# High parts of the first two tiles in two rounds, and the second batch's rows normalised on POOL with their transposes after two scores

## The chip, the cores and the metric

The kernel runs on one core of a Trainium2 chip. The metric is device time in microseconds (us) of one execution, given as the median of several. The engines of the core run their own instruction streams and meet at semaphores: PE (TensorE), DVE (VectorE), ACT (ScalarE), POOL (GpSimd), and SP, which here only issues DMAs.

## The reference

The input is x of shape (2, 128, 16, 16): two batches of 128 channels and 256 pixels. The steps, cut to what matters here:

```python
x = x + conv_ssm(_gn(x))                  # group norm, a scan with data-dependent decay
t = x.reshape(2, 128, 256).transpose(0, 2, 1)       # 256 tokens of 128 features per batch
t = t + attention(_ln_t(t))               # 8 heads of 16, softmax with a recency bias
t = t + ffn(_ln_t(t))                     # comparisons, a shift, one-hot writes
# _ln_t: (t - mean) / sqrt(var + 1e-5) over the 128 features
# attention: qkv = t @ w_qkv.T ; softmax(q k^T / 4 + bias) v ; @ w_out.T + b_out
```

The change lies between the end of the scan and the first attention scores: in the layer norm of the tokens, the product with w_qkv, and the form in which q and k are prepared.

## The kernel before

**Tiling.** A batch has two tiles of 128 tokens, four in all: t = 0, 1 belong to batch 0 and t = 2, 3 to batch 1. Within a batch the kernel works by groups of four heads, g = 0 to 3 (two groups for each batch), and by heads h = 0 to 15.

**From tokens to stacks.** `t1` holds the tokens by row. `by_channel(b)` transposes two tiles on PE into `xtT_ps`, and ACT copies them to `xtT`; the program of each engine has a function of this name (ACT line 403, PE line 864). For batch 0 the transposes take `t1` itself, since the mean is already taken out of the centred weights and the scale `trs` is applied later, as q, k and v leave PSUM. For batch 1 DVE's `norm_tokens(1)` (line 604) first writes normalised rows `xt`, and the transposes wait for them. `qkv(t)` (PE line 874) multiplies a tile with the 384 columns of the weights into bank 2 + t.

q and k are held as sums of fp16 numbers: a high part and a low part. `parts[:, t, o, h, slot, :]` has four slots for each head, o = 0 for q and o = 1 for k. q holds high, high, low, low in the slots 0 to 3, and k holds high, low, high, low, so that one product over 64 rows yields all four cross products. `high_parts(t)` (ACT line 409) fills both high slots of q in one instruction and both of k in another. `low_parts(t)` (DVE line 619) writes slot 3 of q and k from the PSUM value and slot 0. `second_lows(t)` (POOL line 295) copies these to the remaining slot (2 for q, 1 for k) and counts `s_dup`.

`transpose_stacks(g)` (PE line 889) waits for `s_dup` of both tiles of its batch and transposes eight 128x128 blocks into one PSUM bank. The lower 64 rows belong to even heads and are copied to SBUF by ACT (`even_stacks`), the upper 64 to odd heads and are copied by DVE (`odd_stacks`). Group 0 is copied in two halves each, so that the first two heads can start early. `scores_by_query(h)` (PE line 915) makes a head's scores, two matmuls into bank 0 or 1, and DVE's `largest(h)` (line 719) takes the row maxima. After four heads these maxima, split in two fp16 numbers (`mparts`), are transposed by `shift_rows(g)` and become extra rows of the stacks. `scores_by_key(h)` then makes the shifted scores that ACT exponentiates.

**Order of work.** Nothing is scheduled by a planner. Each engine's stream is written out by hand, and an engine executes it strictly in order, so an instruction that waits holds back all behind it. Around the change the streams are:

```python
# PE:   by_channel(0); qkv(0); qkv(1); 5 warm matmuls; by_channel(1); transpose_stacks(0), (1);
#       scores_by_query(0), (1); qkv(2); qkv(3); scores_by_query(2); 2 warm; scores_by_query(3); transpose_wout; ...
# ACT:  by_channel(0); trs of batch 0; high_parts(0), (1); trs of batch 1; by_channel(1);
#       even_stacks(0), (1); high_parts(2); v_part(0), (1); high_parts(3); woutT; v_part(2), (3); ...
# DVE:  low_parts(0), (1); norm_tokens(1); odd_stacks(0); largest(0), (1); odd_stacks(1); largest(2);
#       low_parts(2); largest(3); low_parts(3); largest(4); odd_shifts(0); ...
# POOL: memsets of stacks and mparts; second_lows(0), (1); qmk; wout_pad; small tables; t1b; second_lows(2), (3); ...
```

The warm matmuls (`keep_warm`, line 799) multiply zeros and their result is not used. `qmk` is the distance table that `scores_by_key` adds, `wout_pad` the padded output weights, and `t1b` the tokens plus output bias, needed by the residual at the far end. All waiting instructions involved are on POOL, PE, ACT and DVE; SP issues three loads at the start and two stores at the end, and ACT issues its parameter loads at the start.

## Time and profile before

| what | value |
|---|---|
| median of 2 runs | 55.79 us (55.79 to 55.8) |
| the profiled execution's own time | 55.7 us |
| its span from first to last instruction | 54.0 us |
| outside the span | 1.7 us |
| PE busy | 42.2 us, 78% |
| DVE busy | 41.6 us, 77% |
| ACT busy | 29.1 us, 54% |
| POOL busy | 19.5 us, 36% |

The span is that of one execution taken by the hardware profiler. No engine is busy throughout; two are busy for about three quarters of the span. Busy shares are averages over stages with different limits, so the question for one change is which wait ends last in its stage. The warm matmuls count as PE's busy time. Moments in the trace are microseconds from the start of the span, and an instruction's duration includes its latency, so that two successive instructions of an engine can overlap in the rows.

### The profile page before, as it was taken

The page shows a single profiled execution, that of the slowest core. Times are in us where ns is not written, and L with a number is a line of the kernel's source. Part 1 is how long each engine was busy: PE and PEld are TensorE (multiplying, and loading weights), DVE is VectorE, ACT ScalarE, POOL GpSimd, SP SyncE. Part 2 cuts the span into 40 slices and gives each one's busy share as a digit, 9 for nine tenths or more (in the row PEclk, how much of TensorE's full clock was granted, in tenths as well). Part 3 has the DMA queues.
Part 4 walks back from the last instruction along what each step waited for, and adds up shares of the span by engine and source line. Part 5 has one row for each costly group of instructions (what it writes and reads, how often), then busy time and mean ns, then how long its engine had stood idle before and what let it go on. Part 6 is the DMA issues. An engine that isn't in the chain of part 4 may idle for free.

```text
span 54.0 us, 1021 instructions
## 1 busy us (share of the span) xinstructions
PE 42.2 (78%) x317; PEld 26.6 (49%) x317; DVE 41.6 (77%) x140; ACT 29.1 (54%) x65; POOL 19.5 (36%) x51
## 2 busy tenths in 40 slices
PE   0999999699984899359958978997792997994410
PEld 0332689384523665039823855694760456632300
DVE  2799769479857589999799999988558996749620
ACT  4500673767490999557995198088298060066010
POOL 4788350399998989420000040130000800021000
PEclk9999996569999999999999999999999999999995
DMA  0291100000000000000000000000000000002002
GB/s 0 95 284 18 28 21 0 0 0 0 0 0 6 0 0 0 0 0 12 0 0 0 0 0 0 0 12 0 0 6 0 0 0 0 0 0 97 6 0 97
DMA packets 1565, 0.92 MB, mean 17 GB/s; under 512 B 404, under 2 KB 1560, under 8 KB 1560
## 3 DMA queue, kind: packets, MB, share of 16 engines
q1 hardware_dynamic: 1104, 0.79, 4.5%
q10 hardware_dynamic: 456, 0.08, 0.7%
q8 instruction: 2, 0.03, 0.3%
q14 instruction: 3, 0.02, 0.2%
HBM read 0.60 MB, written 0.26 MB: 16 GB/s over the span
## 4 chain that ended last, share of the span: by engine, by line
PE 40%; DVE 36%; ACT 10%; issue 7%; POOL 1%; DVEq 0%; ACTq 0%
PE ps L799 9%; DVE negmax L725 6%; PE ps L979 4%; ACT probs L476 4%; PE ps L960 4%; PE ps L929 3%; PE ps L995 3%; PE ps L901 3%; PE ps L962 3%; DVE stacks L641 3%; PE ps L848 2%; DVE above L686 2%; PE ps L825 2%; DVE oT L666 2%; DVE fst L677 2%
## 5 line engine op out<-in xcount | busy, mean ns | idle before, releaser
L799 PE MATMUL ps<-warm 128*128 128x512 bf16 x35 | 11.0, 450 | 1.3 <-DVE warm L521 1.3
L725 DVE TENSOR_REDUCE negmax<-ps 128x2 f32<-128x512 f32 x16 | 10.7, 675 | 0.7 <-PE ps L929 0.6
L476 ACT ACTIVATE probs<-ps 128x1024 f32<-128x1024 f32 x8 | 8.0, 1021 | 3.6 <-PE ps L962 3.5
L331 POOL TENSOR_TENSOR on<-pvq,rsum 128x256 f32<-128x256 f32 x3 | 1.9, 623 | 16.8 <-DVE rsum L656 16.8
L960 PE MATMUL ps<-stacks 128*128 128x256 f16 x32 | 7.0, 273 | 0.7 <-ACT stacks L454 0.7
L962 PE MATMUL ps<-qmk,ident 128*128 128x256 f16 (+1 forms) x32 | 6.6, 246 | 0.0
L799 PEld LDWEIGHTS ps<-warm 128*128 128x128 bf16 x35 | 3.6, 110 | 5.8 <-issue 2.6
L929 PE MATMUL ps<-stacks 128*128 128x256 f16 x32 | 6.0, 273 | 0.5 <-DVE negmax L725 0.3
L979 PE MATMUL ps<-probs,v_aug 128*32 128x256 f32 x64 | 4.3, 384 | 1.3 <-ACT probs L476 1.1
L960 PEld LDWEIGHTS ps<-stacks 128*128 128x128 f16 x32 | 3.1, 98 | 1.2 <-ACT stacks L454 0.8
L929 PEld LDWEIGHTS ps<-stacks 128*128 128x128 f16 x32 | 2.4, 97 | 2.4 <-issue 1.6
L979 PEld LDWEIGHTS ps<-probs,v_aug 128*32 128x32 f32 x64 | 1.8, 109 | 3.1 <-issue 2.0
L962 PEld LDWEIGHTS ps<-qmk,ident 128*128 128x128 f16 x32 | 3.1, 98 | 0.2
L450 ACT COPY stacks<-ps 64x1024 f16<-64x1024 f16 x3 | 3.0, 1007 | 0.3 <-PE ps L901 0.3
L879 PE MATMUL ps<-wT,xtT 128*128 128x384 f32 x8 | 3.0, 496 | 0.1
L470 ACT ACTIVATE t<-t,neg_fm,one_frs 128x128 f32<-128x128 f32 x4 | 1.8, 486 | 2.3 <-POOL neg_fm L340 2.3
L461 ACT ACTIVATE fln<-fmv 128x2 f32<-128x2 f32 x2 | 0.4, 204 | 4.3 <-DVE fmv L679 4.3
L995 PE MATMUL ps<-woutT,oT 128*128 128x128 f32 x16 | 2.4, 285 | 0.3 <-DVE oT L666 0.3
L943 PE MATMUL ps<-ident,mparts 128*128 128x128 f16 x8 | 1.1, 224 | 1.9 <-DVE mparts L733 1.9
L901 PE MATMUL ps<-ident,parts 128*128 128x128 f16 x32 | 2.3, 219 | 0.3 <-POOL parts L300 0.3
L454 ACT COPY stacks<-ps 64x512 f16<-64x512 f16 x4 | 2.3, 582 | 0.3 <-PE ps L943 0.2
L995 PEld LDWEIGHTS ps<-woutT,oT 128*128 128x128 f32 x16 | 2.1, 191 | 0.6 <-DVE oT L666 0.5
(151 smaller groups left out, 91.8 us busy)
## 6 DMA issues: line engine op xcount, KB each, us to landing
x_sb<-in_x_dram SPq DMA_DIRECT2D x1, 256.0 KB, 2.9
out_dram<-y_sb SPq DMA_DIRECT2D x2, 128.0 KB, 1.7
wqkv_sb<-in_L_attn_w_qkv_dram SPq DMA_DIRECT2D x1, 192.0 KB, 3.0
wout_sb<-in_L_attn_w_out_dram SPq DMA_DIRECT2D x1, 64.0 KB, 3.1
bout_bc<-in_L_attn_b_out_dram ACTq DMA_DIRECT2D x1, 64.0 KB, 4.0
params<-in_L_conv_ln_w_dram ACTq DMA_DIRECT2D x1, 1.0 KB
params<-in_L_conv_ln_b_dram ACTq DMA_DIRECT2D x1, 1.0 KB
params<-in_L_conv_dt_w_dram ACTq DMA_DIRECT2D x1, 0.5 KB
```

Of the source, the lines that this page charges most:

```text
L450: act.copy(group_stacks(g, 0)[0:P // 2], stacks_ps[g][0:P // 2]).then_inc(s_even, 1)
L454: act.copy(qT.rearrange("p (a e) t -> p a e t", e=2)[P // 2:P, 2 * (g % 2):2 * (g % 2) + 2, 0, HW * (g // 2):HW * (g // 2 + 1)], mT_ps[P / ...
L476: act.activation(probs[:, 2 * c:2 * c + 2, :, :].rearrange("p h k q -> p (h k q)"), s2_ps[c % 2].rearrange("p a n -> p (a n)"), ACT.Exp, s ...
L725: dve.tensor_reduce(negmax[:, g, :, quadrant], s1_ps[h % 2].rearrange("p (q k) -> p q k", q=HALVES), AX_X, ALU.max, negate=True).then_inc( ...
L799: pe.matmul(ps[:, bank, :], warm[:, 0:P], warm[:], start=True, stop=True)
L879: pe.matmul(qkv_ps[:, t, 0:3 * P], xtT[:, P * t:P * (t + 1)], wT[:, 0:3, :].rearrange("p k h -> p (k h)"), start=True, stop=True).then_inc ...
L901: last = pe.transpose(stacks_ps[g][:, o, a, P * t:P * (t + 1)], parts[:, 2 * b + t, o, h:h + 2, :, :] .rearrange("p h i d -> p (h i d)"), ...
L929: last = pe.matmul(s1_ps[h % 2][:, HW * t:HW * (t + 1)], qT[:, e, HW * b + P * t:HW * b + P * (t + 1)], kT[:, e, HW * b:HW * (b + 1)], sta ...
L960: pe.matmul(dst, kT[:, e, HW * b + P * t:HW * b + P * (t + 1)], qT[:, e, HW * b:HW * (b + 1)], start=True, stop=False)
L962: last = pe.matmul(dst[:, P * t:HW], ident16[:], qmk[:, 0:HW - P * t], start=False, stop=True)
L979: last = pe.matmul(pv_ps[g][VW * j:VW * (j + 1), :], v_aug[:, 2 * b + t, HG * (g % 2) + j, :], probs[:, HG * g + j, t, :], start=(t == 0), ...
L995: last = pe.matmul(proj_ps[b][:, t, :], oT[:, 2 * b + g, P * t:P * (t + 1)], woutT[:, g, :], start=(g == 0), stop=(g == 1))
```

## The change

Five things change. (1) ACT's high parts of tiles 0 and 1: the first round writes slot 0 of q and k together, one instruction for each tile, and counts `s_hi0`. A second round, `second_highs(t)`, copies slot 0 to the other high slot, again one instruction for each tile, from SBUF, and counts `s_hi1`. Both tiles have their first round before either has its second. (2) DVE's low parts of these tiles wait for `s_hi0` only, and `transpose_stacks` also waits for `s_hi1`. (3) `norm_tokens(1)` leaves DVE; POOL writes the same rows with `tensor_scalar`, behind `second_lows(1)`. (4) `by_channel(1)` on PE moves from before `transpose_stacks(0)` to behind `scores_by_query(1)`, and on ACT from before `even_stacks(0)` to behind it. Its PSUM destination moves from bank 1 to bank 5, which `qkv(3)` writes later. (5) On POOL, `wout_pad` comes before `qmk`, and `second_lows(2)` and `(3)` come before `t1b`. No DMA is added, removed or moved.

```diff
@@ -161,7 +161,7 @@
         xcT_ps = ps[:, 2:6:2, 0:HW]
         z_ps = [ps[:, 3, HW + D * b:HW + D * (b + 1)] for b in range(B)]
         kb_ps = ps[:, 5, HW:HW + D]
-        xtT_ps = ps[:, 0:2, 0:HW]
+        xtT_ps = ps[:, 0:6:5, 0:HW]
         qkv_ps = ps[:, 2:6, :]
         stacks_ps = [ps[:, bank, :].bitcast(F16).rearrange("p (o a t) -> p o a t", o=2, a=2) for bank in (6, 7, 6, 6)]
         s1_ps = [ps[:, 0, :], ps[:, 1, :]]
@@ -195,6 +195,7 @@
         s_xtTp, s_xtT, s_qkv = sem("xtT_done"), sem("xtT_ready"), sem("qkv_done")
         s_hi, s_v, s_lo = sem("hi_ready"), sem("v_ready"), sem("lo_ready")
         s_dup = sem("lo_copied")
+        s_hi0, s_hi1 = sem("first_highs"), sem("second_highs")
         s_stacks, s_even, s_odd = sem("stacks_done"), sem("even_stacks"), sem("odd_stacks")
         s_even0, s_odd0 = sem("first_even_stacks"), sem("first_odd_stacks")
         s_s1, s_max, s_mp, s_mT = sem("s1_done"), sem("max_ready"), sem("mparts_ready"), sem("mT_done")
@@ -303,14 +304,20 @@
 
             second_lows(0)
             second_lows(1)
+            pool.wait_ge(s_trs, 2)
+            for t in tiles(1):
+                pool.tensor_scalar(xt[:, t, :], t1[:, t, :], tmv[:, t, 0:1], trs[:, t:t + 1],
+                                   ALU.subtract, ALU.mult).then_inc(s_xt, 1)
             pool.wait_ge(s_dup, 2)
-            link(pool.iota(qmk[:], pattern=[[1, HW]], base=0, channel_multiplier=-1,
-                           allow_small_or_imprecise_dtypes=True))
-            link(pool.tensor_scalar(qmk[:], qmk[:], 0.0, 0.0, ALU.max, ALU.add), s=s_consts)
+            pool.wait_ge(s_xt, 2)
             link(pool.memset(wout_pad[:], 0.0))
             pool.wait_ge(s_wout, 16)
             pool.tensor_copy(wout_pad[:].rearrange("p g j w -> p (g j) w")[:, :, 0:HD],
                              wout_sb[:].rearrange("p (h d) -> p h d", d=HD)).then_inc(s_wpad, 1)
+            pool.wait_ge(s_wpad, 1)
+            link(pool.iota(qmk[:], pattern=[[1, HW]], base=0, channel_multiplier=-1,
+                           allow_small_or_imprecise_dtypes=True))
+            link(pool.tensor_scalar(qmk[:], qmk[:], 0.0, 0.0, ALU.max, ALU.add), s=s_consts)
             link(pool.iota(iota_i[:], pattern=[[1, D]], base=0, channel_multiplier=0,
                       allow_small_or_imprecise_dtypes=True), s=s_consts)
             link(pool.iota(index_less_16[:], pattern=[[1, D]], base=-D, channel_multiplier=0,
@@ -318,13 +325,13 @@
 
             pool.memset(eq2[:], 0.0).then_inc(s_eqz, 1)
 
+            second_lows(2)
+            second_lows(3)
             pool.wait_ge(s_bout, 16)
             for b in range(B):
                 pool.wait_ge(s_t1, b + 1)
                 for t in tiles(b):
                     pool.tensor_tensor(t1b[:, t, :], t1[:, t, :], bout_bc[:], ALU.add).then_inc(s_t1b, 1)
-            second_lows(2)
-            second_lows(3)
 
             for g in range(NG - 1):
                 pool.wait_ge(s_rsum, g + 1)
@@ -409,13 +416,18 @@
             def high_parts(t):
                 act.wait_ge(s_qkv, t + 1)
                 if t < HALVES:
-                    act.activation(parts[:, t, 0, :, 0:2, :], twice(qkv_ps[:, t, 0:P]), ACT.Identity,
-                                   scale=trs[:, t:t + 1]).then_inc(s_hi, 1)
-                    act.activation(parts[:, t, 1, :, 0:4:2, :], twice(qkv_ps[:, t, P:2 * P]), ACT.Identity,
-                                   scale=trs[:, t:t + 1]).then_inc(s_hi, 1)
+                    act.activation(parts[:, t, :, :, 0, :].rearrange("p o h d -> p (o h) d"),
+                                   qkv_ps[:, t, 0:2 * P].rearrange("p (g d) -> p g d", d=HD), ACT.Identity,
+                                   scale=trs[:, t:t + 1]).then_inc(s_hi0, 1)
                     return
                 act.copy(parts[:, t, 0, :, 0:2, :], twice(qkv_ps[:, t, 0:P])).then_inc(s_hi, 1)
                 act.copy(parts[:, t, 1, :, 0:4:2, :], twice(qkv_ps[:, t, P:2 * P])).then_inc(s_hi, 1)
+
+            def second_highs(t):
+                act.wait_ge(s_hi0, t + 1)
+                slot = parts[:, t, 0, :, 1, :]
+                both = bass.AP(slot.tensor, slot.offset, [slot.ap[0], [HEADS * 4 * HD + HD, 2], [4 * HD, HEADS], [1, HD]])
+                act.copy(both, parts[:, t, :, :, 0, :]).then_inc(s_hi1, 1)
 
             by_channel(0)
             for b in range(B):
@@ -427,6 +439,8 @@
                     act.wait_ge(s_trs, 1)
                     high_parts(0)
                     high_parts(1)
+                    second_highs(0)
+                    second_highs(1)
 
 
             def v_part(t):
@@ -477,8 +491,8 @@
                                s2_ps[c % 2].rearrange("p a n -> p (a n)"), ACT.Exp, scale=DECAY)\
                    .then_inc(s_exp, 1)
 
+            even_stacks(0)
             by_channel(1)
-            even_stacks(0)
             even_stacks(1)
             high_parts(2)
             v_part(0)
@@ -601,14 +615,6 @@
                     dve.wait_ge(s_tst, t + 1)
                     dve.bn_aggr(tmv[:, t, :], tst[:, t, :]).then_inc(s_tmv, 1)
 
-            def norm_tokens(b):
-                dve.wait_ge(s_trs, b + 1)
-                dve.wait_ge(s_tmv, 2 * b + 2)
-                for t in tiles(b):
-                    dve.scalar_tensor_tensor(xt[:, t, :], t1[:, t, :], tmv[:, t, 0:1],
-                                             trs[:, t:t + 1].broadcast_to([P, C]), ALU.subtract, ALU.mult)\
-                       .then_inc(s_xt, 1)
-
             scan(0)
             add_y0(0)
             aggregate(0)
@@ -617,8 +623,8 @@
             aggregate(1)
 
             def low_parts(t):
-                dve.wait_ge(s_hi, 2 * t + 2)
                 if t < HALVES:
+                    dve.wait_ge(s_hi0, t + 1)
                     dve.wait_ge(s_trs, 1)
                     dve.scalar_tensor_tensor(parts[:, t, :, :, 3, :].rearrange("p o h d -> p (o h) d"),
                                              qkv_ps[:, t, 0:2 * P].rearrange("p (g d) -> p g d", d=HD),
@@ -626,6 +632,7 @@
                                              parts[:, t, :, :, 0, :].rearrange("p o h d -> p (o h) d"),
                                              ALU.mult, ALU.subtract).then_inc(s_lo, 1)
                     return
+                dve.wait_ge(s_hi, 2 * (t - HALVES) + 2)
                 dve.tensor_tensor(parts[:, t, :, :, 3, :],
                                   qkv_ps[:, t, 0:2 * P].rearrange("p (o h d) -> p o h d", o=2, d=HD),
                                   parts[:, t, :, :, 0, :], ALU.subtract).then_inc(s_lo, 1)
@@ -735,7 +742,6 @@
 
             low_parts(0)
             low_parts(1)
-            norm_tokens(1)
             odd_stacks(0)
             largest(0)
             largest(1)
@@ -884,13 +890,13 @@
             qkv(0)
             qkv(1)
             keep_warm(WARM_SCAN, 7)
-            by_channel(1)
             pe.wait_ge(s_consts, 1)
 
             def transpose_stacks(g):
 
                 b = g // 2
                 pe.wait_ge(s_dup, HALVES * (b + 1))
+                pe.wait_ge(s_hi1, HALVES)
                 if g >= 2:
                     pe.wait_ge(s_even0 if g == 2 else s_even, 2)
                     pe.wait_ge(s_odd0 if g == 2 else s_odd, 2)
@@ -1030,6 +1036,7 @@
             transpose_stacks(1)
             scores_by_query(0)
             scores_by_query(1)
+            by_channel(1)
             qkv(2)
             qkv(3)
             scores_by_query(2)
```

## Rows read from the trace of the kernel before

**Rows 1.** The page of the profile: the span, and the TensorE clock in 40 slices.
```profile
span 54.0 us, 1021 instructions
...
PEclk9999996569999999999999999999999999999995
```

**Rows 2.** Chain of waits, 13.4 to 24.7 us: start, us, engine, tile and line.
```profile
14.42 0.47 ACT parts L412
...
15.62 0.37 ACT parts L414
...
16.42 0.76 DVE xt L608 x2
...
17.22 0.33 PE ps L871
17.55 0.46 PE ps L901 x8
...
18.03 0.59 ACT stacks L447
...
18.66 0.41 PE ps L929 x2
...
19.09 1.29 DVE negmax L725 x2
...
20.42 0.69 DVE stacks L641
...
21.14 0.37 DVE negmax L725
...
24.05 0.62 PE ps L901 x8
```

**Rows 3.** Timeline of POOL, 12 to 24.6 us: start, us, line, operation, shapes.
```profile
15.55 0.53 POOL L302 MEMSET mparts<- 128x512 f32 x1
16.15 0.88 POOL L300 COPY parts<-parts 128x256 f16<-128x256 f16 x2
...
17.54 1.09 POOL L309 TENSOR_SCALAR qmk<-qmk 128x256 f16<-128x256 f16 x1
```

**Rows 4.** Timeline of POOL at 16.6 us, and both operations by line (min/median/max ns).
```profile
16.57 0.46 POOL L300 COPY parts<-parts 128x256 f16<-128x256 f16 x1
...
L300 POOL COPY parts<-parts x4: 397/400/458, 16.1 to 23.6; 128x256 f16<-128x256 f16 x4
...
L608 DVE SCALAR_TENSOR_TENSOR xt<-t,tmv,trs x2: 343/414/484, 16.4 to 16.7; 128x128 f32<-128x128 f32 x2
```

**Rows 5.** Timeline of PE, 14 to 24.6 us.
```profile
13.83 1.13 PE L879 MATMUL ps<-wT,xtT 128*128 128x384 f32 x3
14.80 1.24 PE L799 MATMUL ps<-warm 128*128 128x512 bf16 x5
...
18.66 0.61 PE L929 MATMUL ps<-stacks 128*128 128x256 f16 x4 [0.23 <-ACT stacks L447]
19.11 1.46 PE L879 MATMUL ps<-wT,xtT 128*128 128x384 f32 x4
20.40 0.38 PE L929 MATMUL ps<-stacks 128*128 128x256 f16 x2
```

**Rows 6.** Timeline, 12.45 to 13.0 us: batch 0's transposes and their copy.
```profile
12.49 0.38 PE L871 MATMUL ps<-ident,t 128*128 128x128 f32 x2
...
12.91 0.38 ACT L406 COPY xtT<-ps 128x256 f32<-128x256 f32 x1
```

**Rows 7.** Groups by line and form: a POOL, an ACT and a DVE operation.
```profile
L277 POOL TENSOR_SCALAR diag<-ident,rs 128x128 f32<-128x128 f32 x2 | 0.8, 394 | 1.0 <-ACT rs L374 1.0
...
L380 ACT ACTIVATE y<-x_sb,neg_ms,one_s 128x256 f32<-128x256 f32 x2 | 1.2, 592 | 0.2 <-DVE neg_ms L551 0.2
...
L623 DVE SCALAR_TENSOR_TENSOR parts<-ps,trs,parts 128x256 f16<-128x256 f32 x2 | 1.0, 484 | 0.6 <-ACT parts L414 0.6
```

**Rows 8.** Busy time by stretch, 22 to 23 us; the clock stands after POOL's column.
```profile
22.00:23.00 1.00, 0.36 (x2) 0.08 (x2) 0.95 (x3) 0.34 (x2) 0.40 (x1) 1.00 0.00 0
```

## Prediction

> **What bounds the kernel now.** I read the page first, to see that no engine is full and that the clock of TensorE is at its high level in all of the slices that the change touches [rows 1]. The stretch that the change touches is short, so the second view is the chain of waits from 13.4 to 24.7 us. It goes from ACT's four high-part instructions to DVE's normalised rows, then PE's transposes of these rows (17.22, 0.33) and, in PE's order behind them, the eight stack transposes (17.55, 0.46); ACT's first half of the even stacks at 18.03, the scores at 18.66, two maxima at 19.09, a stack copy, and the third maximum at 21.14 [rows 2]. Two things should be seen. The stack transposes are held by the transposes of batch 1, which they don't need. And from 19.09 on DVE runs with hardly a gap: 19.09 + 1.29 = 20.38, then 20.42 + 0.69 = 21.11, then 21.14.
>
> Third, the timelines of POOL and PE, for what stands just behind the chain. POOL's own queue reaches `second_lows(0)` at 16.15, after a memset that ends at 15.55 + 0.53 = 16.08, and both copies end at 17.03 [rows 3]. So the chain through DVE's rows leads POOL's arrival by very little. On PE, the four matmuls of `qkv(2)` and `qkv(3)` start at 19.11 and `scores_by_query(2)` follows them at 20.40, 1.29 later; its two matmuls end at 20.78 [rows 5], while DVE takes them at 21.14. That is a slack of 0.34 us (with 0.02 for the release), and it is the only one.
>
> **High parts in two rounds.** `qkv(0)` releases ACT at 14.42, and an instruction of this kind takes 0.47 [rows 2]. `qkv(1)` ends at 13.83 + 1.13 = 14.96 [rows 5]; so the second tile's first round runs from 14.99 to 15.46. DVE's low parts take 0.48 each [rows 7], and so end at about 15.4 and 15.96, the second against 16.5 before. That saves nothing on POOL, whose memset ends at 16.08 in any case: `second_lows(0)` still starts at 16.15. The second round is a copy from SBUF, of which the trace has no row; it lies between 0.37 (an ACT high-part step from PSUM [rows 2]) and 0.59 (ACT reading 256 columns from SBUF with scale and bias [rows 7]). I take 0.5, nearer to the row with the SBUF source. Two of them behind 15.46 end at 16.2 to 16.65; the cover is POOL's last copy at 17.0, and past that every excess would be paid. The batch-1 scale `trs`, two small instructions behind them, is then ready by about 17.0 at the latest, when POOL first asks. Cost: nothing; gain by itself: nothing.
>
> **Rows leave DVE.** 0.76 us of DVE work goes [rows 2], but DVE then waits for the stacks until 17.7, so the saving is idle time. A smaller effect is real. POOL's second copy takes 0.46 where its shortest takes 0.40, and DVE's row operation 0.48 where its other takes 0.34, and these two overlap [rows 4]. With DVE's gone, POOL's copies end at 16.57 + 0.40 = 16.97, not 17.03. The Trainium skill, page "SBUF — State Buffer", section "Who interferes with whom", says that a DVE instruction with two SBUF inputs contends with a GpSimd instruction that reads SBUF; by that rule the pair here slows, and the trace agrees in sign, with 0.06 for POOL and 0.14 for DVE. Without it the sum below would be 0.06 larger.
>
> **Stack transposes.** Nothing now stands before them on PE, so they start 0.05 after POOL, at 17.02. The same eight for group 2 take 0.62 [rows 2], so they end at 17.64, and with 0.04 for the release ACT and DVE start at 17.68, where they started at 18.03. Gain at this point: 0.35. The scores follow at 18.66 - 0.35 = 18.31, the two maxima at 18.74 to 20.03, and DVE's stack copy ends at 20.76.
>
> **Transposes of batch 1 behind the scores.** Before, these and their copy were done by 17.95 and hidden. Now PE, ACT and PE again stand in line. The four matmuls of the first two scores take 0.45 to the next start (18.66 to 19.11 [rows 5]), so the row transposes start at 18.76. The pair of batch 0 started at 12.49, its copy on ACT at 12.91, 0.42 later, and took 0.38 [rows 6]. Hence the copy runs from 19.18 to 19.56, and with 0.05 to PE `qkv(2)` starts at 19.61 where it started at 19.11: 0.50 later. `scores_by_query(2)` stands behind both `qkv`, 1.29 later: 20.90. Its 0.38 and 0.02 for the release bring DVE's third maximum to 21.30 where it was 21.14. The lead of 0.35 is gone, the slack of 0.34 is used up, and the path is 0.16 late. DVE idles from 20.76 to 21.30.
>
> The rows themselves: POOL has `tensor_scalar` on 128x128 at 0.39 [rows 7] and, at the upper end, 1.09 for one of 256 columns in place [rows 3]. I take 0.45 to 0.55 each, since the 0.39 row has the same shape but one scalar operand from SBUF, and 1.09 is for twice the columns; then they are done at 17.9 to 18.1, ahead of PE's 18.76, and cost nothing. At 1.09 each they end at 16.99 + 2.2 = 19.2, the second transpose starts at 19.24, and its copy at 19.6, not 19.18: 0.42 more.
>
> **Behind it.** ACT: `by_channel(1)` waits at 18.74 or so until 19.18, and behind it `even_stacks(1)` starts at about 19.45 where it did at 18.99; it ends near 20.45. `scores_by_query(4)` needs it only after the third maximum, at about 22. `high_parts(2)` comes at 20.5 and `high_parts(3)` ends near 22.2, against low parts on DVE at 21.9 and 23.3, which need the tile 2 and tile 3 high parts. All of it is hidden; the closest, tile 3, has about one us. POOL: two row operations, about 1 us, are added before the tables, and 1.69 of `t1b` moves behind `second_lows(3)`; the tables end near 21.1 where `second_lows(2)` waits for DVE until past 22.3, and the residual wants `t1b` at 37, so that order costs nothing and gains nothing. SP and the DMAs have no part. From 21.14 on the old chain is DVE, POOL and the stack transposes at 24.05 [rows 2] without slack, so the 0.16 goes through to the end.
>
> **The sum.** At the start of `qkv(2)`: the lead of 0.35 against a new hand-over of 0.42 + 0.38 + 0.05 = 0.85 leaves +0.50. At DVE's third maximum: +0.50 less the slack of 0.34 leaves +0.16, and nothing behind it adds or absorbs. The profiled execution took 55.7, so the new one should take 55.86. The median of the runs shown is 0.09 above that execution, so the prediction is 55.95, rounded to 56.0.
>
> **Rivals.**
> - The lead is kept. If `scores_by_query(2)` were not held by the new round trip, DVE's lead of 0.35 at the first scores would reach the end: 55.79 - 0.35 = 55.4. For it speaks that DVE is the near-full engine after 19.09; against it that PE's order puts `qkv(2)` and `qkv(3)` before these scores, and that their 1.29 is measured. Partial forms (a shorter hand-over) lie between 55.5 and 55.9.
> - POOL's rows are late. From 0.9 us each on, the second row is ready after PE asks. At 1.09 the time is 55.95 + 0.42 = 56.4. For it: `L309` at 1.09; against: `L277` at 0.39 on the same shape.
> - The clock falls. PE's wide matmuls now pause from 16.04 (13.83's successors end at 14.80 + 1.24) to the `qkv` at 19.61, where it was 19.11, and PE idles for 1.0 us in one piece. From the point where the granted clock drops to 1.2 GHz in this stretch, the two `qkv` (1.29) and the scores before and after them (0.45, 0.38) take twice as long: up to +2.1, so 57.5 to 58.1, slower by over 2%. The clock did drop once, in slices 7 to 9 after a run of small matmuls [rows 1]. Against it, between 22 and 23 us PE was busy for 0.36 only and the clock stayed at 1.00, that is 2.4 GHz [rows 8].
>
> **Chances.** The forecast, 55.8 to 56.2, has 0.58; the lead kept in whole or in part, 55.3 to 55.8, 0.18; late rows or another new hand-over, 56.2 to 56.6, 0.15; the clock, 0.06; several delays together that come to over 2%, 0.01; something unforeseen that gains over 2%, 0.02. Two per cent, about what a measurement of this kernel can tell from no change, is 1.1 us: slower means 56.9 or more, faster 54.7 or less. Only the clock and the several delays reach the first, 0.06 + 0.01. So faster 0.02, same 0.91, slower 0.07. The range takes the forecast and most of both neighbours: 55.5 to 56.4.
>
> **What would show it.** `second_lows(0)` still starts near 16.15, which shows POOL as the new bound; stack transposes near 17.0; ACT's first stack copy near 17.7; POOL's rows done before 18.7; ACT's `xtT` copy near 19.2; `qkv(2)` near 19.6; the third maximum near 21.3 with DVE idle before it, released by PE; the stack transposes of group 2 near 24.2. I am wrong if that last moment is at or before 24.05, if POOL's low copies start early, or if the clock row shows a new dip after 17 us.

## The result and the profile after

The changed kernel takes 56.38 us (median of 20 runs, 55.97 to 57.27) against 55.81 us for the kernel before (19 runs). The ratio is 1.0088, 95% interval [1.0056, 1.012]. A second set of the same kernel gave 56.18 against 55.82 us, ratio 1.0051 [1.0017, 1.0085]. The medians are over all executions; each ratio compares only the faster group of executions of either kernel. By the ratios the change costs 0.3 to 0.5 us, well inside 2%. The prediction was 56.0, range 55.5 to 56.4.

One thing must be known before the profiles are compared. Ahead of the edit, where all kernels here have the same instructions, TensorE's clock falls to 1.2 GHz for a stretch whose place differs between executions, and with it `qkv(0)` starts at 13.2 to 14.5 us. The clock rows of two profiles of the changed kernel, the first and the second, show it (40 slices of the span, 9 is the high level of 2.4 GHz, 5 the low one; the kernel before is in [rows 1]):

```profile
span 55.0 us, 1024 instructions
...
PEclk9999999755999999999999999999999999999998
```

```profile
span 54.3 us, 1024 instructions
...
PEclk9999985599999999999999999999999999999965
```

In the first profile `qkv(0)` starts at 14.43 us, in the second at 13.37, beside 13.44 in the kernel before. The late stretch falls on matmuls that nothing hides, the early one largely on matmuls ahead of a wait of PE for ACT: eight of them (L838) took 2.07 us in the second profile instead of 1.16, and the matmuls behind that wait (L854) still started at 10.33, against 10.56. The same three matmuls, first in the first profile, then in the second:

```profile
12.33 0.85 PE L866 MATMUL ps<-ident,wc 128*128 128x128 f32 x3
```

```profile
11.60 0.49 PE L866 MATMUL ps<-ident,wc 128*128 128x128 f32 x3
```

The first one's extra 1.0 us of span against the kernel before is therefore no effect of the stage that was edited. Both kernels have such executions. Each execution has its mean granted clock on record, and the profiles show what it goes with: 0.947 to 0.959 with an early low stretch, 0.965 to 0.967 with a late one, 0.989 or more, at a time under 56.5 us, with none. Sorted by it, the mean times are (number of executions in brackets; the kernel before from the three later sets, the changed one from its two):

| low stretch | before | changed |
|---|---|---|
| early | 55.62 us (17) | 56.05 us (12) |
| none | 55.73 us (26) | 56.31 us (5) |
| late | 56.69 us (8) | 56.70 us (2) |

So the change costs 0.4 us in the first case, 0.6 in the second and nothing in the third, of which only two executions of the changed kernel are on record. Both kernels also have executions of 56.9 to 57.4 us, of which neither has a profile; their means agree within 0.1 us. The two ratios above differ because their sets hold these cases in different shares.

The second profile is the one to lay beside [rows 2]. Its chain of waits from 16 to 24.6 us (start, us, engine, tile and line; L301, L877, L885, L907, L935 and L732 are L300, L871, L879, L901, L929 and L725 of before):

```profile
15.59 0.54 POOL mparts L303
...
16.18 0.75 POOL parts L301 x2
...
17.02 0.62 PE ps L907 x8
...
17.67 0.59 ACT stacks L461
...
18.30 0.61 PE ps L935 x4
18.91 0.23 PE ps L877 x2
...
19.17 0.38 ACT xtT L413
...
19.68 1.53 PE ps L885 x4
21.21 0.23 PE ps L935 x2
...
21.47 0.69 DVE negmax L732
22.16 0.34 DVE parts L636
```

The chain now comes through POOL's memset, as forecast, and reaches the first stack copies at 17.67 where it was at 18.03 [rows 2]. Then, where it ran through DVE's maxima, it runs through PE's transposes of batch 1, ACT's copy and both `qkv`. DVE's timeline shows the cost as a gap (start, us, line, operation; in brackets the idle time before it and who ended it):

```profile
18.73 1.29 DVE L732 TENSOR_REDUCE negmax<-ps 128x2 f32<-128x512 f32 x2 [0.29 <-PE ps L935]
20.06 0.69 DVE L648 COPY stacks<-ps 64x1024 f16<-64x1024 f16 x1
21.47 0.69 DVE L732 TENSOR_REDUCE negmax<-ps 128x2 f32<-128x512 f32 x1 [0.72 <-PE ps L935]
```

The third maximum waits 0.72 us for PE; before, it followed the copy at once (21.11, 21.14). The chain reaches group 2's stack transposes at 24.37 instead of 24.05, and the span ends at 54.3 instead of 54.0.

The table gives the same moments in us, one profile for each row. "First copy" is POOL's `second_lows(0)`; the third maximum and group 2's transposes are given from there, which takes out most of what the stage ahead does.

| kernel | qkv(0) | first copy | stack transposes | third maximum | group 2 | span |
|---|---|---|---|---|---|---|
| before | 13.44 | 16.15 | +1.23 | +4.99 | +7.90 | 54.0 |
| before, second profile | 13.23 | 16.04 | +1.16 | +4.92 | +7.82 | 53.8 |
| changed, first | 14.43 | 16.55 | +1.00 | +5.45 | +8.35 | 55.0 |
| changed, second | 13.37 | 16.18 | +0.84 | +5.29 | +8.19 | 54.3 |
| e1, third scores first | 13.32 | 16.38 | +0.83 | +4.59 | +7.71 | 54.0 |
| e2, rows on DVE | 14.52 | 16.64 | +1.00 | +5.45 | +8.34 | 55.0 |
| e2 again | 13.31 | 16.38 | +1.05 | +5.50 | +8.39 | 54.7 |
| e3, two rounds only | 14.31 | 16.41 | +1.73 | +5.49 | +8.39 | 54.8 |
| e4, interleaved | 13.35 | 16.41 | +0.84 | +4.60 | +7.50 | 54.0 |
| e5, transposes between | 13.30 | 16.37 | +1.06 | +4.96 | +7.86 | 54.2 |
| e6, memset late | 13.31 | 15.79 | +0.84 | +5.29 | +8.19 | 54.0 |
| e8, memset late in before | 14.41 | 16.89 | +1.47 | +5.23 | +8.13 | 55.0 |
| e9, high parts as before | 14.38 | 17.30 | +1.19 | +5.64 | +8.54 | 55.6 |
| e7, e4 and e6 | 13.28 | 15.50 | +0.90 | +4.65 | +7.71 | 53.2 |

From group 2's transposes to the end of the span it is 29.8 to 30.1 us in every row: nothing behind the stage absorbs or adds more than 0.3 us. (With `qkv(0)` late, as in the first profile after and those of e2, e3, e8 and e9, the copies wait for DVE's low parts, so the first copy is no clean origin there.)

### The profile page after: what moved, and what is told of

The parts are those of the page before. It is cut to its first block, busy times and chain, and to the rows that moved or that the text cites. A ratio compares the mean times of both kernels' runs of the same rounds, so it can differ in the third digit from the quotient of the medians.

```text
span 55.0 us, 1024 instructions
## 1 busy us (share of the span) xinstructions
PE 42.7 (78%) x317; PEld 27.4 (50%) x317; DVE 40.9 (74%) x138; ACT 29.2 (53%) x65; POOL 21.1 (38%) x53
## 4 chain that ended last, share of the span: by engine, by line
PE 46%; DVE 30%; ACT 9%; issue 7%; POOL 2%; DVEq 0%; ACTq 0%; POOLq 0%
PE ps L805 10%; PE ps L885 6%; PE ps L935 4%; PE ps L985 4%; ACT probs L490 4%; PE ps L966 4%; PE ps L907 3%; PE ps L1001 3%; PE ps L968 3%; DVE negmax L732 3%; POOL parts L301 2%; PE ps L854 2%; DVE above L693 2%; PE ps L831 2%; PE ps L820 2%
## 5 line engine op out<-in xcount | busy, mean ns | idle before, releaser
L732 DVE TENSOR_REDUCE negmax<-ps 128x2 f32<-128x512 f32 x16 | 10.7, 674 | 1.5 <-PE ps L935 1.4
L935 PE MATMUL ps<-stacks 128*128 128x256 f16 x32 | 6.0, 273 | 0.2 <-ACT stacks L461 0.2
L885 PE MATMUL ps<-wT,xtT 128*128 128x384 f32 x8 | 3.1, 505 | 0.7 <-ACT xtT L413 0.6
L935 PEld LDWEIGHTS ps<-stacks 128*128 128x128 f16 x32 | 2.4, 97 | 2.1 <-issue 1.3
L907 PE MATMUL ps<-ident,parts 128*128 128x128 f16 x32 | 2.3, 219 | 0.8 <-POOL parts L301 0.8
L907 PEld LDWEIGHTS ps<-ident,parts 128*128 128x128 f16 x32 | 1.8, 97 | 1.7 <-issue 1.2
```

The lines of the kernel that those rows point to most:

```text
L732: dve.tensor_reduce(negmax[:, g, :, quadrant], s1_ps[h % 2].rearrange("p (q k) -> p q k", q=HALVES), AX_X, ALU.max, negate=True).then_inc( ...
L885: pe.matmul(qkv_ps[:, t, 0:3 * P], xtT[:, P * t:P * (t + 1)], wT[:, 0:3, :].rearrange("p k h -> p (k h)"), start=True, stop=True).then_inc ...
L907: last = pe.transpose(stacks_ps[g][:, o, a, P * t:P * (t + 1)], parts[:, 2 * b + t, o, h:h + 2, :, :] .rearrange("p h i d -> p (h i d)"), ...
L935: last = pe.matmul(s1_ps[h % 2][:, HW * t:HW * (t + 1)], qT[:, e, HW * b + P * t:HW * b + P * (t + 1)], kT[:, e, HW * b:HW * (b + 1)], sta ...
```

## The experiments

**The changed kernel again**, for the second profile used above.

> The changed kernel once more, for a second profile. Two theories of the 0.5 us that it lost. Hand-over: the transposes of batch 1 with their copy now stand in line before qkv(2); counted from the start of qkv(0), the third maximum comes about 0.16 us later than in the kernel before when the stage before runs as it did there (7.70 us after qkv(0) before, so about 7.85). Clock: the stretch at 1.2 GHz, which lay at 8.3 to 11.6 us before and at 10.4 to 13.8 us in the first profile after, lies late by accident and delays qkv(0) itself by up to 1 us; then another profile may show it early, with a span near 54.3 and qkv(0) near 13.5. Both can be true: I expect a span of 54.2 to 54.7 and a ratio of 1.003 to 1.012.

Both theories were borne out: span 54.3 with the low clock early and `qkv(0)` at 13.37; and the third maximum 8.10 us after `qkv(0)` (7.70 before), 0.25 more than the 7.85 that I expected. Ratio 1.0051 [1.0017, 1.0085].

**e1: the third scores ahead of both qkv.**

```diff
             by_channel(1)
+            scores_by_query(2)
             qkv(2)
             qkv(3)
-            scores_by_query(2)
             keep_warm(WARM_MAX, 6)
             scores_by_query(3)
```

> The changed kernel with scores_by_query(2) moved ahead of qkv(2) and qkv(3) on PE, into the gap in which PE waits for ACT's copy. Hand-over theory: DVE's third maximum follows its stack copy without a gap, 0.5 us earlier than in the changed kernel; the fourth scores, still behind both qkv, then hold the fourth maximum, so of this some 0.2 to 0.3 us is left at the stack transposes of group 2. Time 0.2 to 0.3 us under the changed kernel. Rival (late rows on POOL): these scores go ahead of nothing, the rows still end at about 18.6 to 19.1, and qkv(2) starts no earlier; gain under 0.1. Clock theory: no gain beyond what the place of the low clock does by chance.

Measured 55.68 us, ratio to before 0.998 [0.9958, 1.0003], against 1.0051 for the changed kernel in the same set. One reordering gives back the whole loss. DVE's timeline:

```profile
20.24 0.69 DVE L648 COPY stacks<-ps 64x1024 f16<-64x1024 f16 x1
20.97 0.69 DVE L732 TENSOR_REDUCE negmax<-ps 128x2 f32<-128x512 f32 x1
21.58 0.41 DVE L636 TENSOR_TENSOR parts<-ps,parts 128x256 f16<-128x256 f32 x1
22.12 0.69 DVE L732 TENSOR_REDUCE negmax<-ps 128x2 f32<-128x512 f32 x1
```

The gap of 0.72 is gone; the third maximum is at +4.59 instead of +5.29. Of these 0.70, 0.48 is left at group 2's transposes (+7.71), where I expected 0.2 to 0.3. The fourth maximum starts at 22.12, 0.54 after the low parts began, where it takes 0.34 if nothing holds it (e4, below), since its scores still stand behind both `qkv`. The hand-over theory holds. Late rows on POOL as the cause are excluded by e2 (below): with the rows on DVE, ready long before PE asks, the third maximum still comes 4.45 us after the stack transposes, as in the changed kernel (5.50 less 1.05, and 5.29 less 0.84).

**e4: interleaved.**

```diff
             by_channel(1)
+            scores_by_query(2)
             qkv(2)
+            scores_by_query(3)
             qkv(3)
-            scores_by_query(2)
             keep_warm(WARM_MAX, 6)
-            scores_by_query(3)
```

> The changed kernel with PE's order scores 2, qkv(2), scores 3, qkv(3), two warm matmuls behind the transposes of batch 1. Hand-over theory: the third scores fill the gap of the hand-over and the fourth are held by one qkv instead of two, so DVE's maxima run without a gap, and the stack transposes of group 2 come about 7.5 us after POOL's first low copy (8.19 in the changed kernel, 7.90 in the kernel before, 7.71 with the third scores alone ahead). Time 0.2 us under the variant with the third scores alone, 55.4 to 55.5. Rival: DVE's low parts of tile 3 wait for ACT's high parts, since qkv(3) is later; then nothing is gained over that variant.

Group 2 comes at +7.50, as expected. The fourth maximum now starts with no gap behind the low parts:

```profile
21.01 0.69 DVE L732 TENSOR_REDUCE negmax<-ps 128x2 f32<-128x512 f32 x1
21.61 0.41 DVE L636 TENSOR_TENSOR parts<-ps,parts 128x256 f16<-128x256 f32 x1
21.95 0.68 DVE L732 TENSOR_REDUCE negmax<-ps 128x2 f32<-128x512 f32 x1
```

In time it was 55.71 us where I expected 55.4 to 55.5, ratio 0.9967 [0.9923, 1.0011]: under 1 at the centre, but not apart from e1 or from the kernel before. The three executions with an early low stretch took 55.14 to 55.45 us, 0.4 us less than such executions of the kernel before in this set (55.63); that is about the lead of 0.35, kept. The 0.2 us over e1 is shown by the profile.

**e2: rows back on DVE**, in two sets.

```diff
-            pool.wait_ge(s_trs, 2)
-            for t in tiles(1):
-                pool.tensor_scalar(xt[:, t, :], t1[:, t, :], tmv[:, t, 0:1], trs[:, t:t + 1],
-                                   ALU.subtract, ALU.mult).then_inc(s_xt, 1)
             pool.wait_ge(s_dup, 2)
-            pool.wait_ge(s_xt, 2)
...
             low_parts(1)
+            norm_tokens(1)
             odd_stacks(0)
```

> The changed kernel with the rows of batch 1 normalised on DVE again (norm_tokens(1) behind low_parts(1)), all else as changed: the transposes still stand behind the first two scores. Hand-over theory: the rows are ready by 17.2 instead of about 18.7, but PE asks for them only at about 18.8; time within 0.1 us of the changed kernel, with POOL's second copy 0.06 longer because DVE's rows run beside it. Late-rows theory: PE waits for the second row in the changed kernel; this one is 0.2 to 0.5 us faster.

> The changed kernel with the rows on DVE once more. Its time in the first run was 0.4 us above the changed kernel, while its profile shows qkv(0) 1.1 us later, ahead of the edit, and the same distances behind it. If the place of the low TensorE clock ahead of the stage made that difference, qkv(0) near 13.4 goes with 8.2 us from POOL's first low copy to group 2's transposes and a time of 56.0 to 56.2. If the rows on DVE cost it, the time is 56.4 or more and the distance over 8.3 with qkv(0) near 13.4.

Ratios 1.0156 [1.0116, 1.0196] and 1.0111 [1.0068, 1.0154]: above those of the changed kernel, in the direction that neither theory named. Sorted by the clock, the difference stands in one case only. With an early low stretch the three executions of e2 took 55.97 us on average, no more than the changed kernel (56.05), so there "within 0.1 us" holds. With none, seven took 56.46 against 56.31. The first profile has a late `qkv(0)`. The second is of an execution without a low stretch, with `qkv(0)` at 13.31. It has the stack transposes at +1.05 instead of +0.84, and that 0.2 stays to the end (+8.39 against +8.19). It arises in POOL's copies. First the timeline of e2 again at 16.4 us and that of POOL at 16.3 us, then the same two copies in the changed kernel's second profile:

```profile
16.32 0.35 DVE L617 SCALAR_TENSOR_TENSOR xt<-t,tmv,trs 128x128 f32<-128x128 f32 x1 [0.45 <-ACT trs L431]
16.38 0.55 POOL L301 COPY parts<-parts 128x256 f16<-128x256 f16 x1
...
16.38 0.95 POOL L301 COPY parts<-parts 128x256 f16<-128x256 f16 x2
```

```profile
16.18 0.40 POOL L301 COPY parts<-parts 128x256 f16<-128x256 f16 x1
...
16.92 1.59 POOL L309 TENSOR_SCALAR xt<-t,tmv,trs 128x128 f32<-128x128 f32 x2
```

The pair ends at 16.92 without DVE's rows, 0.74 after its start, and takes 0.95 with them. The changed kernel's profile is of the early case, but e1 and e4, without a low stretch and with the rows on POOL, take 0.74 for the pair as well, and have +0.83 and +0.84. Taking the rows off DVE is thus a gain of 0.2 us by itself where no low stretch occurs, not of 0.06: POOL comes to its copies later there, and DVE's rows run beside both. No profile of e2 shows the early case, and its times show no gain in it. The Trainium skill, page "SBUF — State Buffer", section "Who interferes with whom", says that a DVE instruction with two SBUF inputs contends with a GpSimd instruction that reads SBUF, and calls the port pair that they share "an exclusive lock". The trace agrees that they hinder each other, but the first copy, issued later, grew by 0.15, not by the 0.29 that were left of DVE's instruction (16.32 + 0.35 less 16.38), which a full lock would ask for.

**e5: the transposes of batch 1 between the two stack transposes**, rows on DVE.

```diff
             transpose_stacks(0)
+            by_channel(1)
             transpose_stacks(1)
             scores_by_query(0)
             scores_by_query(1)
-            by_channel(1)
             qkv(2)
```

> The changed kernel with the rows on DVE again and by_channel(1) on PE between transpose_stacks(0) and transpose_stacks(1), so that ACT's copy is over before PE asks for it. Hand-over theory: the lead at the first scores is kept, qkv(2) follows the scores within 0.3 us, the third maximum stands 4.65 to 4.75 us after POOL's first low copy (5.29 changed, 4.99 before), and group 2's transposes about 7.6 after it; 0.25 to 0.3 us faster than the kernel before when the clock lies alike, 55.5. Rival: if what was lost is ACT's (its copy delays even_stacks(1) and the high parts behind it) or POOL's, this one is as slow as the changed kernel.

A miss: third maximum +4.96 and group 2 at +7.86, where I expected 4.65 to 4.75 and 7.6; ratio 1.0031 [0.9992, 1.007]. Two things ate the gain. The stack transposes stand at +1.06, the 0.2 of e2. And the hand-over moved into ACT's order. ACT's timeline:

```profile
18.07 1.06 ACT L456 COPY stacks<-ps 64x512 f16<-64x512 f16 x2 [1.79 <-PE ps L911]
19.03 0.37 ACT L408 COPY xtT<-ps 128x256 f32<-128x256 f32 x1
```

The transposes ended at 18.26, but the copy stands behind both halves of `even_stacks(0)` and ends at 19.40; `qkv(2)` starts at 19.55, 1.48 us after the first stack copy, against 1.08 before and 2.01 in the changed kernel. It is still 0.5 us better than e2 again (+7.86 against +8.39), which differs in PE's order alone. The profile is of an execution without a low stretch, where the rows on DVE cost their 0.2 us; the three executions with an early one took 55.48 us, 0.15 less than the kernel before in the same set.

**e6: POOL's memset behind the rows.**

```diff
-            link(pool.memset(mparts[:].bitcast(F32), 0.0), s=s_pad)
-
             second_lows(0)
             second_lows(1)
...
             pool.wait_ge(s_xt, 2)
+            link(pool.memset(mparts[:].bitcast(F32), 0.0), s=s_pad)
```

> The changed kernel with POOL's memset of mparts moved from before second_lows(0) to behind the rows of batch 1. The prediction said that this memset, and no longer the high parts, holds the low copies. If so, the first low copy starts about 0.15 us after DVE's first low part at 15.4 to 15.6 instead of 16.18, the second at 16.0 behind the second low part, and the stack transposes 0.45 to 0.55 us earlier (16.5); all behind it moves with them, and the time falls by 0.4 to 0.5 us against the changed kernel. Rival: POOL's rows (0.8 us each as now measured) then end at about 18.1 while PE asks at 18.1 to 18.2, and ACT's scale of batch 1 is ready only at 16.4; if PE waits for them, 0.1 to 0.2 of it is lost.

Ratio 0.9982 [0.9951, 1.0013], 0.4 us under the changed kernel by the second ratio and 0.6 by the first. Without a low stretch, the case of its profile, it is 0.65 us (55.66 against 56.31). POOL's timeline:

```profile
14.78 0.95 POOL L295 MEMSET stacks<- 64x1024 f32 x1
15.79 0.74 POOL L301 COPY parts<-parts 128x256 f16<-128x256 f16 x2
16.52 1.59 POOL L307 TENSOR_SCALAR xt<-t,tmv,trs 128x128 f32<-128x128 f32 x2
18.23 0.53 POOL L311 MEMSET mparts<- 128x512 f32 x1
```

The copies start at 15.79, against 16.38 and 16.41 in e1 and e4, and not yet where DVE's first low part would let them, because the memset of the stacks ends only at 15.73. All distances behind are those of the changed kernel (+0.84, +5.29, +8.19). So POOL's memset does hold the changed kernel, and the loss behind is independent of it.

**e8: the same memset late in the kernel before.**

```diff
-            link(pool.memset(mparts[:].bitcast(F32), 0.0), s=s_pad)
-
             second_lows(0)
             second_lows(1)
             pool.wait_ge(s_dup, 2)
+            link(pool.memset(mparts[:].bitcast(F32), 0.0), s=s_pad)
```

> The kernel before with only POOL's memset of mparts moved behind second_lows(1). By the reading of its chain of waits, POOL is not what holds it: the transposes of batch 1 end at 17.55, after the low copies at 17.03. The first low copy should come at about 15.85, the second still waits for DVE's second low part at 16.50 and ends near 17.0, and the stack transposes stand where they were. Ratio 1.000, within 0.003. Rival: POOL already bounds the kernel before; then up to 0.4 us is gained.

Ratio 0.997 [0.9939, 1.0001]: 0.34 us at most, and none that the runs can tell, so the kernel before was at the least not bound there as the changed one is (0.4 to 0.6 us, e6). Its profile fell on a late `qkv(0)` (14.41) with almost the clock row of the first profile after, and so the two are a pair for that case; POOL waits 1.13 us for DVE's low part in it, so the place of the memset makes no difference there. Chain of waits of e8, then of the first profile after:

```profile
15.39 0.47 ACT parts L411
...
17.40 0.76 DVE xt L607 x2
...
18.52 0.46 PE ps L900 x8
19.01 0.59 ACT stacks L446
```

```profile
16.00 0.48 ACT parts L419
...
16.50 0.50 DVE parts L629
...
17.05 0.41 POOL parts L301
...
17.55 0.62 PE ps L907 x8
...
18.20 0.59 ACT stacks L461
```

With `qkv(0)` at 14.4 the change brings the first stack copy forward by 0.81 us (19.01 to 18.20), against 0.36 with `qkv(0)` at 13.4, and group 2's transposes from 25.02 to 24.90. There the change is 0.1 us ahead, not 0.3 behind, and the times of that case agree that it costs nothing (56.70 against 56.69).

**e9: high parts as in the kernel before, all else changed.**

```diff
-                    act.activation(parts[:, t, :, :, 0, :].rearrange("p o h d -> p (o h) d"),
-                                   qkv_ps[:, t, 0:2 * P].rearrange("p (g d) -> p g d", d=HD), ACT.Identity,
-                                   scale=trs[:, t:t + 1]).then_inc(s_hi0, 1)
+                    act.activation(parts[:, t, 0, :, 0:2, :], twice(qkv_ps[:, t, 0:P]), ACT.Identity,
+                                   scale=trs[:, t:t + 1]).then_inc(s_hi, 1)
+                    act.activation(parts[:, t, 1, :, 0:4:2, :], twice(qkv_ps[:, t, P:2 * P]), ACT.Identity,
+                                   scale=trs[:, t:t + 1]).then_inc(s_hi, 1)
...
-                    second_highs(0)
-                    second_highs(1)
```

> The changed kernel with the high parts of tiles 0 and 1 as in the kernel before (both slots of q, then both of k, for each tile in turn), all else as changed. By the prediction the two rounds save nothing while POOL's memset ends last: DVE's second low part ends 0.5 us later, near 16.5, so POOL's second copy starts near 16.57 and ends near 16.97 instead of 16.92; 0.05 us on the changed kernel, ratio to it within 0.003. In executions in which qkv(0) starts late (14.4 instead of 13.4) the low parts hold POOL, and there the two rounds are worth 0.1 to 0.5 us. Rival: the two rounds are the real gain of the change; then this is 0.3 us or more slower.

Ratio to before 1.0088 [1.0056, 1.012], that of the changed kernel in its first set and 0.4% above its second. The ratios leave it open, but sorted by the clock its times are no longer than the changed kernel's: 55.92 us in three executions with an early low stretch (changed 56.05), 56.19 in five with none (changed 56.31). The rival's 0.3 us is excluded there; the 0.05 us is too small to see. Its profile is of a late `qkv(0)` with a longer low stretch, and shows the case in which the two rounds count: from ACT's first high part to the stack transposes it is 15.80 to 18.49, 2.69 us, against 15.41 to 17.55, 2.14, in the first profile after. ACT's four instructions run without a gap there, so the slower matmuls don't add to it. POOL and DVE in e9:

```profile
17.40 0.48 DVE L622 SCALAR_TENSOR_TENSOR parts<-ps,trs,parts 128x256 f16<-128x256 f32 x1 [0.24 <-ACT parts L421]
17.49 0.20 ACT L431 ACTIVATE trs<-tln 128x2 f32<-128x2 f32 x1
17.95 0.40 POOL L301 COPY parts<-parts 128x256 f16<-128x256 f16 x1 [0.25 <-DVE parts L622]
```

**e3: the kernel before with the two rounds alone.**

```diff
-                    act.activation(parts[:, t, 0, :, 0:2, :], twice(qkv_ps[:, t, 0:P]), ACT.Identity,
-                                   scale=trs[:, t:t + 1]).then_inc(s_hi, 1)
-                    act.activation(parts[:, t, 1, :, 0:4:2, :], twice(qkv_ps[:, t, P:2 * P]), ACT.Identity,
-                                   scale=trs[:, t:t + 1]).then_inc(s_hi, 1)
+                    act.activation(parts[:, t, :, :, 0, :].rearrange("p o h d -> p (o h) d"),
+                                   qkv_ps[:, t, 0:2 * P].rearrange("p (g d) -> p g d", d=HD), ACT.Identity,
+                                   scale=trs[:, t:t + 1]).then_inc(s_hi0, 1)
...
+                    second_highs(0)
+                    second_highs(1)
```

> The kernel before with only the high parts of tiles 0 and 1 in two rounds; rows on DVE, transposes of batch 1 ahead of the stack transposes. By the sum of the prediction this is worth nothing: DVE's low parts end 0.5 us earlier, but the batch-1 scale still comes near 16.3, so the rows still start near 16.4, and the copies on POOL still start at 16.15 behind its memset. Ratio 1.000, within 0.003. Rival: if ACT's second round from SBUF is slow (0.6 us each) the scale is late and the time is up by 0.2; if the memsets on POOL are earlier in other executions, the shorter way to the low parts gains up to 0.3.

Ratio 1.0082 [1.0019, 1.0144], not the 1.000 within 0.003 that I expected; single times ran from 55.68 to 57.21 us. That ratio rests on three executions with three different clocks, two of them with a late `qkv(0)`. Like beside like there is no loss: 55.68 us at a clock of 0.956 (the kernel before 55.59 to 55.73 at 0.956 and 0.957 in the same set), 56.47 at 0.967 (before 56.47 to 56.79 in the later sets). The profile has `qkv(0)` at 14.31. ACT's first high part comes at 15.28, and the rows, held by the batch-1 scale behind four ACT instructions, start at 17.31:

```profile
16.23 0.70 ACT L424 COPY parts<-parts 128x256 f16<-128x256 f16 x2
16.84 0.20 ACT L429 ACTIVATE tln<-tmv 128x2 f32<-128x2 f32 x1
17.07 0.20 ACT L430 ACTIVATE trs<-tln 128x2 f32<-128x2 f32 x1
```

From the first high part to the rows it is 2.03 us, and 2.01 in e8 (15.39 to 17.40): the two rounds give nothing while the rows, which wait for the scale, lead the chain. That part of the reasoning is borne out, and the high ratio comes from ahead of the stage: four of its six executions have a clock of 0.938 or 0.967, which goes with a late `qkv(0)`.

**The kernel before again**, for a second profile.

> The kernel before once more, for a second profile beside those of the experiments. Expected: POOL's memset of mparts and the two low copies behind it stand within 0.1 us of 15.55 and 16.15 unless the stretch of low TensorE clock lies elsewhere; the span is 53.8 to 54.2 us; and counted from POOL's first low copy, the third maximum starts 4.99 us and the stack transposes of group 2 start 7.90 us later, as in the first profile.

The first copy is at 16.04, the third maximum at +4.92, group 2 at +7.82, 0.07 and 0.08 less than in the first profile, and the span is 53.8. That is how far a distance in the table can be trusted.

**e7: both repairs**, the diffs of e4 and e6 together.

> Both repairs on the changed kernel: PE's order scores 2, qkv(2), scores 3, qkv(3), warm matmuls; and POOL's memset of mparts behind the rows of batch 1. The two were worth 0.69 us (8.19 to 7.50 us from POOL's first low copy to group 2's transposes) and 0.4 to 0.6 us (that copy at 15.79 instead of 16.18 to 16.4) in single profiles. They act in different places, so they should add: copy near 15.8, group 2's transposes near 23.3, span near 53.4, time 55.1; ratio to the kernel before 0.986 to 0.992. Rival: the maxima's conversion needs mparts zeroed; if POOL's memset, now at about 18.2, is late for it, part is lost (it is asked for only near 22).

55.06 us, ratio to before 0.9881 [0.9836, 0.9925]: the fastest of all, 1.2% under the kernel before, and 1.0 to 1.2 us under the changed kernel by its two ratios. All that was expected came true but for the first copy, which was earlier than 15.8. The copies start at 15.50 (the first) and 15.90, group 2's transposes at 23.21, the span is 53.2.

```profile
15.50 0.80 POOL L301 COPY parts<-parts 128x256 f16<-128x256 f16 x2
16.37 1.59 POOL L307 TENSOR_SCALAR xt<-t,tmv,trs 128x128 f32<-128x128 f32 x2
18.07 0.53 POOL L311 MEMSET mparts<- 128x512 f32 x1
```

The distance +7.71 is 0.2 longer than e4's 7.50: 0.06 because the second copy now waits for its low part, and 0.16 because the first of DVE's two conversions of the maxima took 0.34 (21.81 to 22.15) instead of 0.18, while POOL copied low parts of tile 2 beside it (21.72 to 22.12); in e4 the two are apart.

## Why the prediction was right, and what it got wrong

**The time.** The path forecast as the likeliest is the one that occurred, but its cost was put too low: 0.16 us, against 0.3 to 0.5 measured. The first median, 56.38, is outside the 55.8 to 56.2 that I called the forecast and 0.02 inside the range; that it is inside is luck. Of the neighbours I had named, late rows did not cause it.

**POOL's memset as the new bound.** Right when `qkv(0)` starts near 13.4: memset, copies, transposes at 17.02. The hundredth is luck: POOL ended at 16.92 and not 16.97, since its second copy no longer waits for a low part, and PE took 0.10 to start and not 0.05. e6 shows the bound; e8, by its times alone, that the kernel before did not have it to that extent. It is wrong when `qkv(0)` starts near 14.4, which the profile of before did not show; then the low parts hold POOL, and the two rounds, whose gain I put at nothing, are worth about half a microsecond on the way to the stack transposes (e9). The second round was mis-sized as well: 0.35 us for each copy (two in 0.70), not 0.5, so the batch-1 scale was ready at 16.34.

**The lead of 0.35.** First stack copy 17.67 for 17.68, scores at 18.30 for 18.31. I gave the departure of the rows from DVE 0.06 of it; without a low stretch it is 0.2 (e2), since DVE's rows would then run beside both copies and not the second alone.

**The hand-over.** It came as forecast: transposes at 18.75 (18.76), copy at 19.17 (19.18), `qkv(2)` at 19.68 (19.61), DVE idle before the third maximum and released by PE. The step that failed in size is "`scores_by_query(2)` stands behind both `qkv`, 1.29 later: 20.90". It was 21.05, made of two terms. PE started 0.13 after ACT's copy ended (19.55), not 0.05. And the 1.29 came from a row in which PE was never idle; out of a wait the same four matmuls take 1.37 to the next start. The first step is 0.40 instead of the 0.33 of the others, and the same is in the kernel before at `qkv(0)`: starts 13.44, 13.83, 14.16 and 14.48. With that the sum is +0.33 at the third maximum instead of +0.16, and +0.32 at group 2's transposes. That is 0.6% of the time, in both measured intervals ([1.0056, 1.012] and [1.0017, 1.0085]). The rest of the first set's 0.9% is the mixture of cases: two of its fifteen compared executions had a late `qkv(0)` (56.7 us), and five had no low stretch, where the change costs 0.6 us and not 0.4. The likely reason for those is that POOL comes to its copies 0.2 us later there (16.38 in e1, 16.18 in the second profile after), which only a kernel that POOL holds has to pay; no profile of the kernel before in such an execution shows the other side.

**Rows on POOL.** Mis-sized: 0.80 each, not 0.45 to 0.55. They end at 18.51, and PE's weight load for them comes at 18.64, so they stayed hidden by 0.13 us. In the rival's own terms the margin was thinner than I said.

**The rivals.** The lead kept: not by the change as made, but e1 and e4 show that it was there to be kept. The clock: no fall in the stage in any profile but e9's, whose low stretch, begun ahead, lasted to about 15.3 us, over the `qkv` of batch 0; between 17 and 19.7 us the granted clock of both profiles after is 1.00, which is 2.4 GHz. It fell in the stage ahead, in all but the five profiles of e1, e2 again, e4, e5 and e6. I had not made its place part of the sum, and it moves the time of the kernel before by 1.07 us, more than the change does.

**Behind the stage.** POOL's reordered tables and `t1b`, ACT's later `even_stacks(1)` and high parts: all hidden, since from group 2's transposes to the end it is 29.9 us, before and after.

## What to carry to other kernels

When work is moved behind something more urgent on an in-order engine, price the whole round trip that it feeds (PE, ACT, PE: 0.93 us here from transpose to matmul), and then look for what stands behind its return: here the third scores needed nothing of it, and moving them into the gap was worth 0.5 us. A step's duration taken from a busy engine was too short for the same step out of a wait, by 0.08 us here. And a gain that ends at the next queue (POOL's memset) is worth asking for together with the edit of that queue: e7 has both and beats the kernel before by 1.2%, where the change alone lost 0.3 to 0.5 us. Last, sort the executions by what lies ahead of the edit before reading a ratio of few of them: e3's 1.0082 was a mixture and no loss.

## What the runs showed of the hardware

- The same instructions ahead of the edit ran under a low TensorE clock at 8 to 12 us, at 10 to 14 us, for a longer stretch, or not at all, and `qkv(0)` started anywhere from 13.2 to 14.5 us. Executions with the late stretch took 1.07 us longer than those with the early one in the kernel before (56.69 and 55.62), 0.65 in the changed one (56.70 and 56.05). What the change costs depends on it: 0.4 us with the early stretch, 0.6 with none, nothing with the late one.
- Where the low clock is absent, POOL's first copy came at 16.37 to 16.41 (e1, e2 again, e4, e5) and not at 16.04 to 16.18, although `qkv(0)` was as early as in the others. The delay comes from ahead: POOL's `diag`, which waits for ACT, starts at 7.59 in e1 and 7.29 in the second profile after, before the low stretch begins there. Why that wait ends later is not shown.
- POOL's `tensor_scalar` on 128x128 fp32 took 0.80 us with two scalar operands from SBUF (subtract, multiply) and 0.39 with one (multiply, add) [rows 7]. Whether the number of operands makes the difference was not tested.
- Two fp16 copies on POOL took 0.74 us alone and 0.95 beside DVE's two-input instructions.
